# Quantised feed-forward: the rounding of six pairs of input rows on GpSimd, block statistics in PSUM, a padded inner width

## The chip, the cores and the metric

One core of a Trainium2 chip. The time is device time in microseconds of one execution of the whole program on that core; three executions of the kernel before have a median of 720.57 us.

## The reference

Two layers of gated cross-attention and feed-forward on x of 2 x 1024 rows of 256. The change lies in the feed-forward of the first layer, in which both inputs of each product are quantised in blocks of 16 along a row:

```python
def fp4_quant_dequant(x):
    xb = x.reshape(shape[:-1] + (shape[-1] // 16, 16))
    scale = jnp.maximum(jnp.max(jnp.abs(xb), axis=-1, keepdims=True) / 6.0, 1e-12)
    xn = xb / scale
    q = _GRID[jnp.searchsorted(_MID, jnp.abs(xn))] * jnp.sign(xn) * scale
    return q.reshape(shape)

gate = fp4_linear(x, w_gate)          # 256 -> 704
y = fp4_linear(x, w_up)               # 256 -> 704
h = jax.nn.silu(gate) * y
return fp4_linear(h, w_down)          # 704 -> 256, h quantised again

x = x + jnp.tanh(g_xattn[0]) * xattn_0(layernorm(x), ctx)
x = x + jnp.tanh(g_ffn[0]) * ffn_0(layernorm(x))       # this stage
x = x + jnp.tanh(g_xattn[1]) * xattn_1(layernorm(x), ctx)
x = x + jnp.tanh(g_ffn[1]) * ffn_1(layernorm(x))       # mixture of 8 experts
```

## The kernel before

The program is written by hand, one instruction list for each engine, with semaphores between them; the stages are set apart by barriers of all engines. The 2048 rows lie in 16 tiles of 128 rows (x_sb), eight pairs. The stage of the quantised feed-forward begins at barrier 4 and ends at barrier 5, behind which the second attention starts.

A tile goes through the stage so. ScalarE normalises the rows of a pair (f_normalise, L1274). VectorE quantises the pair: f_xscale takes the largest magnitude of each block of 16, divides, and scales the rows (f_ratio, L713 to L716); ScalarE makes the magnitudes (f_xmag, L1280); f_xround rounds in three instructions (f_round, L721 to L723). TensorE transposes a tile of it (f_transpose, L1625) into bank 7 of PSUM, ScalarE takes the high part (f_xhigh), TensorE subtracts it in place (f_xlow, a product with the negative identity, L1630), ScalarE takes the low part (f_xlow). TensorE makes gate and up (f_gate_up, L1423 to L1425: three products for each block, high by high, high by low, low by high) in banks 0 to 3, ScalarE the activation (f_silu, L1299), VectorE the product (f_prod, L771). Then the same quantisation of the 704 inner columns: f_scale (L713 to L716) on VectorE, f_hmag (L1284) on ScalarE, f_hround (L721 to L723) on VectorE. TensorE transposes the inner rows in six blocks, the last of 64 columns (f_h_transpose, banks 4 and 5), ScalarE evicts high and low parts (f_evict, three instructions for each), with f_hlow on TensorE between, TensorE does the down projection (f_down, 18 products, bank 6), VectorE adds the residual (f_residual, L784) and takes moments for the next normalisation (L483).

The work is staggered by hand, in f_step of each engine. In step t, TensorE does gate and up of tile t+1, the inner transposes and the down projection of tile t-1 and the input transposes of tile t+2; VectorE does product, scaling and rounding of tile t, in an even step the scaling of input pair t/2+2 and in an odd step its rounding, and the residual of tile t-1. ScalarE's step is: activation of t+1, high part of t-1, magnitudes of t, high input of t+2, low part of t-1, low input of t+2, and in even steps the magnitudes of an input pair and the normalising of the next. Each engine runs its list in order, so an instruction that waits holds all behind it.

GpSimd has no work in this stage but the inverse deviations at its end, which the second attention waits for. Semaphores count finished tiles; wait() adds a credit that every counter holds from the start.

Of the kernel before, what the change touches and what calls it, by code (L numbers as in the profile page):

```python
# [15 lines left out]
P = 128  # L16
# [54 lines left out]
TIES_DOWN = 1.0 - 2.0 ** -22  # L71
CREDIT = 4
# [45 lines left out]
def build(nc, I, out):  # L118
    with ExitStack() as ctx:
# [6 lines left out]
        def sems(prefix, names):  # L126
# [123 lines left out]
        fs = sb("fs", [P, 2, 2 * D // BLK], F32, ffn)  # L250
        fxT_hi = sb("fxT_hi", [P, 2, KD, P], F32R, ffn)
        fxT_lo = sb("fxT_lo", [P, 2, KD, P], F32R, ffn)
        fh = sb("fh", [P, 2, INTER], F32, ffn)
# [3 lines left out]
        fhs = sb("fhs", [P, 2, INTER // BLK], F32, ffn)  # L257
# [3 lines left out]
        att.close()  # L261

# [53 lines left out]
              "const x0 x1 ctx k v q w1 w2 bias gu up d wg rank eb".split()}  # L316
# [26 lines left out]
        fs_ = sems("f", "xnorm xmag hmag xscaled xq xt xhi xl xlo gate gu silu prod scaled hq ht hthi hl htlo down res")  # L343
# [49 lines left out]
        def _(sp):  # L393
# [50 lines left out]
            sp.dma_start(wg_e[:, :, :], I["L1_ffn_gate"].rearrange("(k p) e -> p k e", p=P)).then_inc(ld["wg"], 16)  # L444
            sp.dma_start(rank[:, :], I["c_rank"]).then_inc(ld["rank"], 16)
# [24 lines left out]
        def _(dve):  # L470
# [283 lines left out]
            def f_xscale(p):  # L754
# [3 lines left out]
                f_ratio(fx[:, :], fa[:, :], fs[:, :, :]).then_inc(fs_["xscaled"], 1)  # L758

            def f_xround(p):  # L760
                wait(dve, fs_["xmag"], p + 1)
                wait(dve, fs_["xt"], 2 * (p - 1))
                f_round(fn[:, p % 2], fa[:, :], fm[:, :], fs[:, :, :]).then_inc(fs_["xq"], 1)

            def f_prod(t, par):
# [5 lines left out]
                dve.tensor_tensor(two(fh[:, par]), two(fth[:, par]), ps[:, 2:4, 0:IH], ALU.mult).then_inc(fs_["prod"], 1)  # L771

            def f_scale(t, par):
                wait(dve, fs_["prod"], t + 1)
                wait(dve, fs_["hq"], t)
                f_ratio(fh[:, par], fha[:, :], fhs[:, :, :]).then_inc(fs_["scaled"], 1)

            def f_hround(t, par):
                wait(dve, fs_["hmag"], t + 1)
                f_round(fh[:, par], fha[:, :], fhm[:, :], fhs[:, :, :]).then_inc(fs_["hq"], 1)  # L780

            def f_residual(t):
                wait(dve, fs_["down"], t + 1)
                dve.scalar_tensor_tensor(out=x_sb[:, t], in0=ps[:, 6, 0:D], scalar=tanh_g[:, 2:3],  # L784
                                         in1=x_sb[:, t], op0=ALU.mult, op1=ALU.add).then_inc(fs_["res"], 1)

            def f_step(t):
                f_prod(t, t % 2)
                f_scale(t, t % 2)
                if t % 2 == 0 and t + 4 < TILES:  # L790
                    f_xscale(t // 2 + 2)
                if t % 2 and t + 3 < TILES:
                    f_xround(t // 2 + 2)
                f_hround(t, t % 2)
                if t:
                    f_residual(t - 1)
                    wait(dve, fs_["res"], t)
                    moments(t - 1)

            for p in range(2):  # L800
                f_xscale(p)
                f_xround(p)
            for t in range(TILES):
                f_step(t)
                if t == EARLY:
                    aggregate(2, last=EARLY)
            f_residual(15)
            wait(dve, fs_["res"], 16)
            moments(15)
# [21 lines left out]
            dve.wait_ge(ld["rank"], 16)  # L831
# [126 lines left out]
        def _(pool):  # L958
# [134 lines left out]
        def _(act):  # L1093
# [192 lines left out]
            def f_xhigh(t, par):  # L1286
                wait(act, fs_["xt"], t + 1)
                wait(act, fs_["gu"], t - 1)
                act.activation(fxT_hi[:, par], ps[:, 7, 0:D].rearrange("p (k n) -> p k n", k=KD), ACT.Copy).then_inc(fs_["xhi"], 1)

            def f_xlow(t, par):

                wait(act, fs_["xl"], t + 1)
                act.activation(fxT_lo[:, par], ps[:, 7, 0:D].rearrange("p (k n) -> p k n", k=KD), ACT.Copy).then_inc(fs_["xlo"], 1)  # L1294
# [607 lines left out]
```

## Time and profile before

| | us |
|---|---|
| median of 3 executions | 720.57 (720.38 to 720.75) |
| the profiled execution, its time | 721.67 |
| the profiled execution, its span | 719.9 |
| TensorE busy (modelled) | 582.6 |
| VectorE busy | 524.5 |
| ScalarE busy | 344.8 |
| GpSimd busy | 270.3 |

The span runs from the first to the last instruction of the profiled execution; 1.8 us of its time lie around it. Matmuls are pipelined and their ends are modelled, so TensorE's busy time is not work at its peak. Busy shares are means over stages with different limits; the stage of the change is a sixth to a quarter of the span, and is read by itself.

### The profile page before, as it was taken

How to read it: one execution, taken by the hardware profiler on the slowest of the kernel's cores; microseconds unless marked ns; L12 is line 12 of the kernel's file. 1: busy time of each engine (PE TensorE's matmuls, PEld its weight loads, DVE VectorE, ACT ScalarE, POOL GpSimd, SP SyncE). 2: the span in 40 equal slices, each digit the busy share in tenths (PEclk: the TensorE clock that was granted, in tenths of full speed). 3: DMA queues.
4: the chain of work that ended last, by engine and by line, in shares of the span. 5: the costliest groups of instructions: out<-in, count | busy, mean ns of one | idle time of the engine just before them, and what ended most of it. 6: DMA issues, size and time to landing. Idle time of an engine off the chain costs nothing.

```text
span 719.9 us, 15611 instructions
## 1 busy us (share of the span) xinstructions
PE 582.6 (81%) x5546; PEld 497.4 (69%) x5546; DVE 524.5 (73%) x1115; ACT 344.8 (48%) x869; POOL 270.3 (38%) x282
## 2 busy tenths in 40 slices
PE   6668999899426899999975899997805999999950
PEld 4257787699423788888864788886703899999940
DVE  6458899578996699999882688986578455445537
ACT  2736677432125545554433567764320655555520
POOL 3547787700200000000010468888323455555420
PEclk9999999999856899999997799999855999999995
DMA  8020000030000000000001400000580222222229
GB/s 234 6 66 2 2 3 2 3 120 1 0 0 0 1 1 1 1 1 1 0 1 30 147 2 3 2 2 3 176 292 24 66 74 79 77 74 82 67 74 314
DMA packets 27731, 36.69 MB, mean 51 GB/s; under 512 B 4156, under 2 KB 22397, under 8 KB 27530
## 3 DMA queue, kind: packets, MB, share of 16 engines
q1 hardware_dynamic: 23914, 25.48, 11.0%
q0 software_dynamic: 3744, 10.23, 4.5%
q8 instruction: 46, 0.75, 0.5%
q14 instruction: 27, 0.22, 0.1%
HBM read 26.39 MB, written 9.31 MB: 50 GB/s over the span
## 4 chain that ended last, share of the span: by engine, by line
PE 30%; DVE 26%; issue 5%; DMA 2%; ACT 2%; POOL 1%; SPq 1%; POOLq 0%; DVEq 0%; ACTq 0%
PE ps L1423 8%; PE ps L1424 7%; PE ps L1425 7%; PE ps L1828 2%; DVE fhs L713 2%; DVE fh L771 2%; DVE smax L598 2%; DVE x_sb L950 2%; PE ps L1539 2%; DVE prob L603 2%; DVE fha L722 2%; DMA el_w<-in_L_ffn_W_dram 1%; DVE fh L723 1%; DVE fha L721 1%; PE ps L1508 1%
## 5 line engine op out<-in xcount | busy, mean ns | idle before, releaser
L980 POOL TENSOR_TENSOR rstd<-mv,eps_col 128x4 f32<-128x4 f32 (+3 forms) x9 | 1.8, 203 | 265.4 <-DVE mv L489 265.4
L1017 POOL TENSOR_TENSOR p_lo<-prob,p_hi 128x616 f16<-128x616 f32 x64 | 87.1, 1361 | 4.0
L478 DVE CAST ehT_hi<-ehid 128x512 fp32r<-128x512 f32 x39 | 16.6, 427 | 62.4 <-ACT ehid L1400 62.4
L1172 ACT ACTIVATE prob<-prob 128x616 f32<-128x616 f32 x64 | 46.0, 718 | 29.4 <-DVE prob L603 29.2
L1011 POOL CAST p_hi<-prob 128x616 f16<-128x616 f32 x64 | 44.6, 696 | 40.7 <-ACT prob L1172 40.5
L1081 POOL DMA_INDIRECT y_rows<-rn,dst_row x39 | 38.7, 992 | 56.3 <-DVE rn L931 56.3
L603 DVE TENSOR_TENSOR prob<-ps,smax 128x308 f32<-128x308 f32 x128 | 55.3, 473 | 2.2
L1180 ACT ACTIVATE pT<-ps 128x512 f32<-128x512 f32 (+1 forms) x96 | 46.5, 520 | 19.0 <-PE ps L1524 18.5
L1077 POOL DMA_INDIRECT rn<-x_rows,src_row x39 | 39.6, 1016 | 34.9 <-DVE dst_row L896 23.3
L1539 PEld LDWEIGHTS ps<-vbd_flat,pT 128*128 128x128 f16 x1600 | 43.3, 96 | 12.8 <-ACT pT L1180 7.3
L1539 PE MATMUL ps<-vbd_flat,pT 128*128 128x34 bf16 (+1 forms) x1600 | 46.1, 182 | 5.5 <-DVE x_sb L627 1.6
L598 DVE TENSOR_REDUCE smax<-ps 128x8 f32<-128x616 f32 x64 | 50.4, 788 | 0.0
L1386 ACT ACTIVATE eh<-ps 128x512 f32<-128x512 f32 x39 | 23.3, 597 | 55.7 <-PE ps L1425 55.6
L1423 PE MATMUL ps<-eh_w,ehT_hi 128*128 x156 | 47.1, 302 | 1.2 <-DVE ehT_lo L479 1.2
L1423 PE MATMUL ps<-wgu_hi,fxT_hi 128*128 128x352 f32 x128 | 46.1, 360 | 0.5 <-ACT fxT_lo L1294 0.5
L1400 ACT ACTIVATE ehid<-ps,eb_now 128x128 f32<-128x128 f32 x156 | 44.2, 366 | 0.9 <-issue 0.9
L1424 PE MATMUL ps<-el_w,ehT_hi 128*128 x156 | 43.9, 281 | 0.0
L1425 PE MATMUL ps<-eh_w,ehT_lo 128*128 x156 | 43.9, 281 | 0.0
L1424 PE MATMUL ps<-wgu_lo,fxT_hi 128*128 128x352 f32 x128 | 42.2, 330 | 0.0
L1425 PE MATMUL ps<-wgu_hi,fxT_lo 128*128 128x352 f32 x128 | 42.1, 329 | 0.0
L1299 ACT ACTIVATE fth<-ps 128x704 f32<-128x704 f32 x16 | 12.1, 758 | 53.5 <-PE ps L1425 53.5
L1423 PE MATMUL ps<-wd_hi,fhT_hi 128*128 128x256 f32 x96 | 31.2, 325 | 6.7 <-ACT fhT_lo L1306 5.4
(300 smaller groups left out, 1945.3 us busy)
## 6 DMA issues: line engine op xcount, KB each, us to landing
el_w<-in_L_ffn_W_dram SPq DMA_DIRECT2D x16, 512.0 KB, 7.3
eh_w<-y_rows SPq DMA_DIRECT2D x16, 256.0 KB, 5.9
x_sb<-in_x_dram SPq DMA_DIRECT2D x4, 512.0 KB, 8.0
x_rows<-rn SPq DMA_DIRECT2D x4, 512.0 KB, 9.2
out_dram<-x_sb SPq DMA_DIRECT2D x16, 128.0 KB, 3.5
stage<-in_L_xattn_W_dram SPq DMA_DIRECT2D x2, 512.0 KB, 4.0
eb<-in_L_ffn_b_dram SPq DMA_DIRECT2D x1, 1024.0 KB, 9.5
w<-in_L_ffn_w_down_dram SPq DMA_DIRECT2D x1, 704.0 KB, 7.6
```

What stands on the lines that cost most here:

```text
L598: ch.link(dve.tensor_reduce(top.rearrange("p (b h) -> p b h", h=HPB), sc, AX.X, ALU.max))
L603: ins = dve.tensor_tensor(dst[:, one].rearrange("p (h m) -> p h m", m=M), sc[:, k], bcast(top[:, k * HPB:(k + 1) * HPB], 2, M), ALU.subtract)
L1011: pool.tensor_copy(p_hi[:, t % 2, c], prob[:, t % 2, c]).then_inc(s["hi"], 1)
L1017: pool.tensor_tensor(p_lo[:, t % 2, c], prob[:, t % 2, c], p_hi[:, t % 2, c], ALU.subtract).then_inc(s["lo"], 1)
L1077: pool.indirect_dma_start(xin[:, j % RING], None, x_rows, bass.IndirectOffsetOnAxis(ap=src_row[:, j:j + 1], axis=0)) .then_inc(xin_at[j % ...
L1172: act.activation(prob[:, par, c], prob[:, par, c], ACT.Exp).then_inc(s["exp"], 1)
L1180: act.activation(dst, ps[:, 4 + g % 2, 0:(c[g + 1] - c[g]) * P // 2], ACT.Copy).then_inc(s["pev"], 1)
L1400: ins = act.activation(ehid[:, j % 2, f], ps[:, 2 + j % 2, f * P:(f + 1) * P], ACT.Relu, bias=eb1_now[:, j % 2, f:f + 1])
L1423: pe.matmul(out, l_hi, r_hi, start=start, stop=False)
L1424: pe.matmul(out, l_hi, r_lo, start=False, stop=False)
L1425: return pe.matmul(out, l_lo, r_hi, start=False, stop=stop)
L1539: ins = pe.matmul(o, pT[:, at], vbd[:, n, b, j, part, 0:w], start=(j == 0 and i == 0), stop=(j == PT - 1 and i == 4), skip_group_check=True)
```

## The change

Five things. (1) The first two pairs of input rows are quantised by VectorE as before (DVE_PAIRS). For the other six VectorE takes only the statistics (f_xstat, in even steps), and GpSimd scales and rounds (f_xquant: one small product, one product over 512 columns; then, after ScalarE's magnitudes, a maximum, an add, a subtraction and a product). fs gets two buffers. (2) The statistics of the inner blocks (fhs) move from SBUF to bank 6 of PSUM; the down projection and the input transposes share bank 7, half each, with waits that keep their openings apart. (3) The inner width is padded from 704 to 768: the last block has 128 rows like the others, with zeros that GpSimd writes once, in fh and in the last rows of the down weights; the evictions and subtractions of the last two blocks become one instruction each. (4) The order of the steps: ScalarE does the magnitudes of tile t behind all evictions of tile t-1; VectorE does the residual of t-1 between the second and the third rounding instruction and the moments of t-2 behind the scaling; TensorE does the input transposes of t+2 directly behind the inner transposes and their subtraction before the last half of the up projection. (5) Two loads far behind this stage share one semaphore.

```diff
+        down_of, xt_of = ps[:, 7, 0:D], ps[:, 7, D:2 * D]
+        fhs = ps[:, 6, 0:2 * (INTER // BLK)].rearrange("p (a n) -> p a n", a=2)
 ...
-            def f_round(v, a, m, s):
+            def f_round(v, a, m, s, between=None):
                 ch.link(dve.scalar_tensor_tensor(out=a, in0=m, scalar=MAGIC, in1=a, op0=ALU.max, op1=ALU.add))
                 ch.link(dve.scalar_tensor_tensor(out=a, in0=m, scalar=MAGIC, in1=a, op0=ALU.max, op1=ALU.subtract))
+                if between is not None:
+                    f_residual(between)
                 return dve.scalar_tensor_tensor(out=v..., in0=a..., scalar=-1.0, in1=bcast(s[:, 0], 2, BLK), op0=ALU.mult, op1=ALU.mult)
 ...
+            def f_xstat(p):
+                wait(dve, fs_["xnorm"], p + 1)
+                wait(dve, fs_["xq"], p - 1)
+                s = fs[:, p % 2]
+                ch.link(dve.tensor_reduce(s[:, 0], ..., AX.X, ALU.max, apply_absolute_value=True))
+                ch.link(dve.tensor_scalar(s[:, 0], s[:, 0], 1.0 / 6.0, 1e-12, ALU.mult, ALU.max))
+                dve.reciprocal(s[:, 1], s[:, 0]).then_inc(fs_["xstat"], 1)
 ...
             def f_step(t):            # VectorE
                 f_prod(t, t % 2)
                 f_scale(t, t % 2)
+                if t >= 2:
+                    wait(dve, fs_["res"], t - 1)
+                    moments(t - 2)
                 if t % 2 == 0 and t + 4 < TILES:
-                    f_xscale(t // 2 + 2)
-                if t % 2 and t + 3 < TILES:
-                    f_xround(t // 2 + 2)
+                    f_xstat(t // 2 + 2)
                 f_hround(t, t % 2)
-                if t:
-                    f_residual(t - 1)
-                    wait(dve, fs_["res"], t)
-                    moments(t - 1)
 ...
+            def f_xquant(p):          # GpSimd
+                pool.wait_ge(fs_["xstat"], p - DVE_PAIRS + 1)
+                wait(pool, fs_["xq"], p)
+                ch.link(pool.tensor_scalar(s[:, 1], s[:, 1], TIES_DOWN, None, ALU.mult))
+                ins = pool.tensor_tensor(blocks(fa[:, :]), blocks(fx[:, :]), bcast(s[:, 1], 2, BLK), ALU.mult)
+                ins.then_inc(fs_["xscaled"], 1)
+                wait(pool, fs_["xmag"], p + 1)
+                ch.link(pool.tensor_scalar(fm[:, :], fm[:, :], MAGIC, None, ALU.max))
+                ch.link(pool.tensor_tensor(fa[:, :], fa[:, :], fm[:, :], ALU.add))
+                ch.link(pool.tensor_tensor(fa[:, :], fa[:, :], fm[:, :], ALU.subtract))
+                wait(pool, fs_["xt"], 2 * (p - 1))
+                pool.tensor_tensor(blocks(fn[:, p % 2]), blocks(fa[:, :]), bcast(s[:, 0], 2, BLK), ALU.mult).then_inc(fs_["xq"], 1)
 ...
                 if t:                 # ScalarE, in f_step
                     wait(act, fs_["down"], t - 2)
-                    f_evict(t - 1, (t - 1) % 2, fs_["ht"], fhT_hi, fs_["hthi"])
-                f_hmag(t)
+                    f_evict(t - 1, (t - 1) % 2, fs_["ht"], fhT_hi, fs_["hthi"], (0,))
                 if t + 2 < TILES:
                     f_xhigh(t + 2, t % 2)
                 if t:
-                    f_evict(t - 1, (t - 1) % 2, fs_["hl"], fhT_lo, fs_["htlo"])
+                    f_evict(t - 1, (t - 1) % 2, fs_["ht"], fhT_hi, fs_["hthi"], (1,))
+                    f_evict(t - 1, (t - 1) % 2, fs_["hl"], fhT_lo, fs_["htlo"], (0,))
                 if t + 2 < TILES:
                     f_xlow(t + 2, t % 2)
+                if t:
+                    f_evict(t - 1, (t - 1) % 2, fs_["hl"], fhT_lo, fs_["htlo"], (1,))
+                f_hmag(t)
 ...
                     f_h_transpose(t - 1, now)      # TensorE, in f_step
+                if t + 2 < TILES:
+                    f_transpose(t + 2)
                 if t + 1 < TILES:
                     f_gate_up(t + 1, new, 1, 0)
                 if t:
                     f_hlow(t - 1, now, 0)
                 if t + 2 < TILES:
-                    f_transpose(t + 2)
+                    f_xlow(t + 2, t % 2)
                 if t + 1 < TILES:
                     f_gate_up(t + 1, new, 1, 1)
                 if t:
                     f_hlow(t - 1, now, 1)
-                if t + 2 < TILES:
-                    f_xlow(t + 2, t % 2)
                 if t:
                     f_down(t - 1, now)
```

## Rows read from the trace of the kernel before

**Rows 1.** Windows, two steady tiles: engines' busy us (instructions), TensorE's granted clock, DMA.

```profile
286.46:304.10 17.64, 16.74 (x110) 15.04 (x109) 16.98 (x28) 8.88 (x23) 0.00 (x0) 1.00 0.01 1
```

**Rows 2.** VectorE in order of time, tiles 12, 13: start, length, line, tiles, [wait].

```profile
348.26 0.87 DVE L771 TENSOR_TENSOR fh<-fth,ps 128x704 f32<-128x704 f32 x1
...
356.79 0.87 DVE L771 TENSOR_TENSOR fh<-fth,ps 128x704 f32<-128x704 f32 x1
...
361.05 0.89 DVE L721 SCALAR_TENSOR_TENSOR fha<-fhm,fha 128x704 f32<-128x704 f32 x1 [0.86 <-ACT fhm L1284]
```

**Rows 3.** VectorE in order of time, one pair of tiles in the steady part.

```profile
298.67 0.68 DVE L713 TENSOR_REDUCE fs<-fx 128x32 f32<-128x512 f32 x1
...
299.98 0.69 DVE L716 SCALAR_TENSOR_TENSOR fa<-fx,fs 128x512 f32<-128x512 f32 x1
300.59 0.88 DVE L721 SCALAR_TENSOR_TENSOR fha<-fhm,fha 128x704 f32<-128x704 f32 x1
...
307.42 0.68 DVE L721 SCALAR_TENSOR_TENSOR fa<-fm,fa 128x512 f32<-128x512 f32 x1
...
309.48 0.88 DVE L721 SCALAR_TENSOR_TENSOR fha<-fhm,fha 128x704 f32<-128x704 f32 x1
```

**Rows 4.** GpSimd's instructions by line and form: count, busy us, mean ns.

```profile
L1002 POOL TENSOR_TENSOR wq_lo<-stage,wq_hi 128x512 fp32r<-128x512 f32 x1 | 1.3, 1255 | 0.0
...
L971 POOL TENSOR_SCALAR pick_no<-count 128x32 f32<-128x32 f32 x1 | 0.3, 330 | 0.1
```

**Rows 5.** TensorE in order of time, one steady tile.

```profile
287.27 0.82 PE L1625 MATMUL ps<-ident,fh 128*128 128x128 f32 x6
287.85 0.40 PE L1423 MATMUL ps<-wgu_hi,fxT_hi 128*128 128x352 f32 x1
...
288.89 0.39 PE L1630 MATMUL ps<-fhT_hi,neg_ident 128*128 128x512 f32 x1
...
291.50 0.39 PE L1423 MATMUL ps<-wd_hi,fhT_hi 128*128 128x256 f32 x1
...
294.01 0.43 PE L1423 MATMUL ps<-wgu_hi,fxT_hi 128*128 128x352 f32 x1
```

**Rows 6.** ScalarE in order of time, an even step's end and the next step.

```profile
300.80 0.64 ACT L1280 ACTIVATE fm<-fa 128x512 f32<-128x512 f32 x1
301.32 1.10 ACT L1274 ACTIVATE fx<-x_sb,shift,rstd 128x256 f32<-128x256 f32 x2
305.11 0.76 ACT L1299 ACTIVATE fth<-ps 128x704 f32<-128x704 f32 x1 [2.69 <-PE ps L1425]
305.77 0.59 ACT L1306 ACTIVATE fhT_hi<-ps 128x512 fp32r<-128x512 f32 x1
...
307.54 0.79 ACT L1284 ACTIVATE fhm<-fha 128x704 f32<-128x704 f32 x1 [0.87 <-DVE fha L716]
308.24 0.36 ACT L1289 ACTIVATE fxT_hi<-ps 128x256 fp32r<-128x256 f32 x1
```

**Rows 7.** GpSimd in order of time, behind the second attention.

```profile
517.30 1.90 POOL L1072 CAST eh_w<-el_w 128x2048 fp32r<-128x2048 f32 x1 [7.09 <-DMA el_w<-in_L_ffn_W_dram]
520.08 3.20 POOL L1072 CAST eh_w<-el_w 128x2048 fp32r<-128x2048 f32 x1 [0.88 <-DMA el_w<-in_L_ffn_W_dram]
```

**Rows 8.** VectorE in order of time, in the preparation and behind the second attention.

```profile
21.57 0.90 DVE L548 TENSOR_TENSOR wq_lo<-stage,wq_hi 128x512 fp32r<-128x512 f32 x1 [2.75 <-ACT wq_hi L1116]
...
519.23 2.29 DVE L826 TENSOR_TENSOR el_w<-el_w,eh_w 128x2048 fp32r<-128x2048 f32 x1 [3.64 <-POOL eh_w L1072]
```

**Rows 9.** TensorE and VectorE in order of time, the stage's end.

```profile
379.40 0.58 PE L1423 MATMUL ps<-wd_hi,fhT_hi 128*128 128x256 f32 x1 [4.54 <-ACT fhT_lo L1306]
...
389.51 0.48 DVE L784 SCALAR_TENSOR_TENSOR x_sb<-ps,tanh_g,x_sb 128x256 f32<-128x256 f32 x1 [4.62 <-PE ps L1425]
...
390.49 0.25 DVE L489 BATCH_NORM_AGGREGATE mv<-bn 128x2 f32<-128x6 f32 x2
```

**Rows 10.** Windows, the stage's end, columns as in rows 1.

```profile
379.40:386.88 7.48, 6.82 (x27) 5.58 (x27) 3.08 (x5) 1.83 (x7) 0.00 (x0) 0.61 0.00 0
```

More of the change, by code:

```diff
@@ L71 @@
 TIES_DOWN = 1.0 - 2.0 ** -22
+DVE_PAIRS = 2
 CREDIT = 4
@@ L315, in build @@
         ld = {n: sem(f"ld_{n}") for n in
-              "const x0 x1 ctx k v q w1 w2 bias gu up d wg rank eb".split()}
+              "const x0 x1 ctx k v q w1 w2 bias gu up d gate eb".split()}
         stored = sem("stored")
@@ L342, in build @@
         fw = sems("fw", "zero ratio mag quant wt hi less lo")
-        fs_ = sems("f", "xnorm xmag hmag xscaled xq xt xhi xl xlo gate gu silu prod scaled hq ht hthi hl htlo down res")
+        fs_ = sems("f", "xnorm xmag hmag xstat xscaled xq xt xhi xl xlo gate gu silu prod scaled hq ht hthi hl htlo down res")
         rt = sems("r", "const xn xt full logit logits_out gates prob both rank spread picked rows meta")
@@ L804, in _ @@
                 f_step(t)
[L805 to L809, printed above, removed]
+            aggregate(2, last=EARLY)
+            wait(dve, fs_["res"], TILES - 1)
+            moments(TILES - 2)
+            f_residual(TILES - 1)
+            wait(dve, fs_["res"], TILES)
+            moments(TILES - 1)
             aggregate(2, first=EARLY)
@@ L830, in _ @@
             dve.wait_ge(rt["logit"], TILES)
-            dve.wait_ge(ld["rank"], 16)
+            dve.wait_ge(ld["gate"], 32)
             E3 = lambda a: a[:, :, :]
@@ L1058, in _ @@
             pool.tensor_scalar(shift1[:, :], shift1[:, :], -1.0, None, ALU.mult).then_inc(rs[1], 1)
-            barrier(pool, 4)
+            pool.wait_ge(rs[1], 2)
+            for w in (wd_hi, wd_lo):
+                ins = pool.memset(two_parts(w[INTER % P:, len(FI) - 1]), 0.0)
+            ins.then_inc(fw["zero"], 1)
+            pool.wait_ge(fw["zero"], 2)
+            barrier(pool, 4)
+            pool.memset(fh[:, :, INTER:], 0.0).then_inc(fw["zero"], 1)
+            def f_xquant(p):
+                s = fs[:, p % 2]
+                blocks = lambda a: a.rearrange("p (g k) -> p g k", k=BLK)
+                pool.wait_ge(fs_["xstat"], p - DVE_PAIRS + 1)
[9 more added lines that the diff above has]
+                pool.tensor_tensor(blocks(fn[:, p % 2]), blocks(fa[:, :]), bcast(s[:, 0], 2, BLK), ALU.mult).then_inc(fs_["xq"], 1)
+            for p in range(DVE_PAIRS, PAIRS):
+                f_xquant(p)
             inverse_deviation(2, 1, last=EARLY)
@@ L1299, in f_silu, with f_evict @@
                 act.activation(fth[:, par].rearrange("p (b n) -> p b n", b=2), ps[:, 0:2, 0:IH], ACT.Silu).then_inc(fs_["silu"], 1)
-            def f_evict(t, par, ready, dst, done):
-                for g in range(2):
+            def f_evict(t, par, ready, dst, done, parts=(0, 1)):
+                for g in parts:
                     wait(act, ready, 2 * t + g + 1)
@@ L1671, in f_xlow @@
                 wait(pe, fs_["xhi"], t + 1)
-                less(ps[:, 7, 0:D], fxT_hi[:, par].rearrange("p k n -> p (k n)")).then_inc(fs_["xl"], 1)
+                less(xt_of, fxT_hi[:, par].rearrange("p k n -> p (k n)")).then_inc(fs_["xl"], 1)
             def f_gate_up(t, par, n, h):
@@ L1697, in f_hlow @@
                 wait(pe, fs_["hthi"], 2 * t + g + 1)
-                if g == 0:
-                    ins = less(ps[:, 4], fhT_hi[:, par, 0:4].rearrange("p j n -> p (j n)"))
-                else:
-                    less(ps[:, 5, 0:P], fhT_hi[:, par, 4])
-                    r = FI[5][1]
-                    ins = less(ps[0:r, 5, P:2 * P], fhT_hi[0:r, par, 5])
+                tiles = range(4 * g, min(4 * g + 4, len(FI)))
+                ins = less(ps[:, 4 + g, 0:len(tiles) * P], fhT_hi[:, par, tiles[0]:tiles[-1] + 1].rearrange("p j n -> p (j n)"))
                 ins.then_inc(fs_["hl"], 1)
@@ L1707, in f_down @@
                 wait(pe, fs_["htlo"], 2 * t + 1)
+                wait(pe, fs_["xlo"], min(t + 4, TILES))
                 wait(pe, fs_["res"], t)
-                for j, (_, r) in enumerate(FI):
+                for j in range(len(FI)):
                     if j == 4:
                         wait(pe, fs_["htlo"], 2 * t + 2)
-                    ins = three(ps[:, 6, 0:D], fhT_hi[0:r, par, j], fhT_lo[0:r, par, j], wd_hi[0:r, j], wd_lo[0:r, j],
+                    ins = three(down_of, fhT_hi[:, par, j], fhT_lo[:, par, j], wd_hi[:, j], wd_lo[:, j],
                                 j == 0, j == len(FI) - 1)
@@ L1774, in _ @@
                 if t == 1:
-                    pe.wait_ge(ld["wg"], 16)
+                    pe.wait_ge(ld["gate"], 32)
                 r_transpose(t)
```

40 lines of the change are left out of this document (20 added, 20 removed).

## The prediction

> **What bounds the kernel now.** I read first the slices of the page for the stage that the diff touches, then its windows, then VectorE's order of time for one pair of tiles, then the other engines' beside it. The stage is the quantised feed-forward, from 227 us to the handover to the second attention at about 392 us. In its steady part two tiles take 17.64 us, and VectorE is busy for 16.98 of them [rows 1]: the reader should see that its instructions stand end to end, while ScalarE is busy for half the time and GpSimd not at all. TensorE is close behind, with 16.74 by its modelled ends [rows 1]. So VectorE sets the pace, with little room under it. From tile 12 on there is no input row left to quantise, VectorE begins to wait (0.86 us for ScalarE's magnitudes), and yet a tile still takes 8.53 us, from product to product (348.26 to 356.79) [rows 2]: by then a chain through three engines is what ends last. What comes off VectorE is therefore worth only the distance to that chain, unless the change shortens the chain too.
>
> **Part by part: the work moved to GpSimd.** Of a pair of input rows VectorE does 1.92 us of statistics and scaling (298.67 to 300.59) and 2.06 us of rounding (307.42 to 309.48); the statistics stay, 1.31 us (298.67 to 299.98) [rows 3]. So 2.67 us a pair leave VectorE, for six pairs: 16.98 becomes 14.3. If nothing else held, a pair would take some 15 us.
>
> GpSimd gets a small product over 32 columns (0.33), four two-input instructions over 512 columns (1.25 each) and one maximum over 512 (0.6, an estimate between 0.33 and 1.25) [rows 4]: about 6 us a pair on an engine that is idle here, and the rows are wanted by TensorE only two tiles later. Their length alone costs nothing; if the pair's six GpSimd instructions took three times that, TensorE would wait for them.
>
> **The reordering: the new chain.** ScalarE now does the evictions of the last inner tile ahead of the magnitudes of this one, VectorE puts the residual between its second and third rounding instruction, TensorE's transposes of the input come earlier. I lay out one tile by rows, with 0 at the start of the six inner transposes. They take 0.58, and a half of the up projection takes 1.04 [rows 5]. That half needs VectorE's product, which starts when VectorE ends the tile before and takes 0.87 [rows 2], so it starts at about 0.8. Then 1.04 for it, some 0.23 and 0.13 for two subtractions, 1.04 for the second half, and the last subtraction ends 0.39 later [rows 5]: 3.6. ScalarE's eviction of 256 columns (0.36, as that of the input's transposes [rows 6]) ends at 4.0, the magnitudes (0.79, starting a little before that end) at 4.8 [rows 6]. VectorE then does its two rounding instructions and the third (0.88 each and some 0.04 between them [rows 3]) and the residual between them (0.48 and the same gap [rows 9]): 8.1, and with 0.06 to TensorE 8.15. Down projection: it starts at 3.4, its 18 products took 2.51 with two switches to 64 rows [rows 5], which the padding removes, and it ends by 5.7, before the residual at 6.6. TensorE then does 2.0 us of gate and waits about 0.6. So a tile takes about **8.15 us** by this chain against 8.82 now; two take 16.3.
>
> VectorE's own order fits into it: from the product, 3.3 us to the end of the scaling, 0.34 of moments, 1.31 of statistics in even tiles, end at 4.85, just when the magnitudes come. No row shows statistics in PSUM. The nearest are the product of 704 columns with one operand there, 0.87 [rows 2], and the rounding of 704 columns from SBUF alone, 0.88 [rows 3]; so I take nothing for the move, and by the same two rows at most 0.1 us a tile either way for five instructions.
>
> The padding of the inner width removes one eviction and one subtraction for each part of a tile; on ScalarE that is off the chain but for the last eviction, which is in the layout above. The zeros are written once by GpSimd while it is idle; TensorE's new wait for them at the start holds twelve warm-up products by an estimated 0.3 us (as the product of 32 columns in [rows 4]), with over 1 us to spare before the first transposes. The merged semaphore of the two gate loads holds nobody.
>
> **The port that two engines share.** This decides the size. GpSimd's cast of 2048 columns took 1.90 us alone and 3.20 when VectorE was inside an instruction with two SBUF operands [rows 7]: 519.23 plus 2.29 is 521.52, and the cast then needed its 1.9 [rows 7, 8]. The other way round, VectorE's subtraction of 512 columns took 0.90 [rows 8] against 0.68 for one of that width here [rows 3]. So one of them waits for the whole of the other's instruction. The statistics in PSUM take two of VectorE's inner instructions out of this; the first two rounding instructions still read two SBUF tensors. In an even tile GpSimd is told to begin at 4.85, plus 0.15: the first rounding instruction has just started. The small product waits for its end (5.8) and takes 0.3, then the 512-column product meets the second rounding instruction and waits until 7.0; it ends at 8.25. ScalarE waits for it, in order, ahead of everything of the next tile: magnitudes of the input (0.52), normalising the next pair (1.02), the activation of the gate (0.66) [rows 6], then the eviction of 512 columns starts at 10.5 and ends at 11.1. TensorE wanted it at about 10.3: it loses 0.8 to 0.9, and the odd tile takes 9.0. The even tile takes 8.15 to 8.45, by who gets the port between the two rounding instructions. Pair: 17.4 to 17.6, against 17.64. I take **17.5**.
>
> The Trainium skill, page "SBUF — State Buffer", section "Who interferes with whom", states this as a rule: a VectorE instruction with two SBUF inputs contends with a GpSimd instruction that reads SBUF, and whichever issues first keeps the pair of ports for the whole instruction. The trace agrees (1.90 against 3.20). By that rule, which lets an instruction with one SBUF input run free, the statistics in PSUM are what makes the move possible at all, and the two rounding instructions that still read SBUF twice are what speaks against it: with the rule 714.6, as summed below; without it the first rival.
>
> **Sum, with the port shared.** Five pairs at 17.64 - 17.5 = 0.14: 0.7. The sixth has no normalising behind it, so ScalarE is hardly late: 1.1. Tiles 12 to 15 and the end: from the product of tile 12 to the last statistics it takes 42.5 us now (348.26 to 390.74 [rows 2, 9]). After: three tiles at 8.15, 8.15 and 7.9 (the last without input), 24.2. Then the last inner tile: today TensorE sits 4.54 us before the down projection of tile 14 [rows 9], because ScalarE does the magnitudes of tile 15 first, and the clock granted in the next 7.48 us is 0.61, the lower level, 1.2 GHz, for most of it [rows 10]. In the new order that down projection runs at 2.4 us of the layout, hidden under VectorE; the last inner rows are ready at 7.4, then transposes, evictions, subtractions and 18 products to 12.1, residual, moments and statistics to 13.5. At the lower clock that last run would cost up to 2.5 more; TensorE idles 2.8 us before it, less than today. I take 14.1. So 42.5 becomes 38.3: 4.2. Together 0.7 + 1.1 + 4.2 = **6.0 us**. The profiled execution has a span of 719.9 and a time of 721.67; its time would be 715.7. Against the median of 720.57 that is **714.6 us**.
>
> **Rivals.** (1) *The port does not collide*: GpSimd gets through before or beside the rounding. For it: VectorE could be a little later than I place it. Against: GpSimd and the first rounding are released by the same VectorE instruction. Then a pair is 16.35: 6 x 1.29 = 7.7, with 4.2 gives 11.9: 708.7. (2) *GpSimd holds the port against VectorE*: the 512-column product gets in between the two rounding instructions (1.25 on the chain of every even tile, pair 18.0), and the add, subtract and product that follow meet the odd tile's first rounding instruction too (up to another 1.25). Pair 19.2: 6 x 1.6 = 9.6 lost less 4.2 gives 726. It turns slower from pairs of 18.34 on, since 4.2 us over six pairs is 0.7. For it: the 0.90 of [rows 8]. Against: the rounding instruction is queued first, and by my layout GpSimd's second part ends at 13.7, with the odd rounding from 14.1. (3) *It brings nothing that can be measured*: the chain is some 0.4 us longer a tile than laid out (ScalarE now has all the evictions ahead of the magnitudes) and the clock falls at the end: pairs at 18.0, end gain 2: 720.7.
>
> **How the numbers follow.** A measurement of this kernel tells about 0.2% from no change, 1.4 us. Port shared as laid out 0.58, 712.5 to 717; no collision 0.23, 707.5 to 711; GpSimd against VectorE 0.10; no change 0.09. Faster 0.81, same 0.09, slower 0.10. The range reaches from the second case to the edge of the third: 707.5 to 719.5.
>
> **What would show it.** After: VectorE with gaps ahead of its rounding; odd tiles of about 9.0 and even of 8.2 to 8.5; GpSimd's first 512-column product at about 2 us instead of 1.25 and starting under a rounding instruction; ScalarE's magnitudes of the input waiting for GpSimd; after tile 12 tiles of 8.15; no 4.5 us hole of TensorE at the end. Even and odd tiles both at 8.2 would be the first rival; rounding instructions of 1.3 us or more the second. I am wrong outright if the first-to-second rounding gap or the clock makes tiles without GpSimd work longer than 8.5.

## The result, and the profile after

The changed kernel takes 709.77 us (median of four executions, 708.87 to 710.36) against 720.53 for the kernel before on the same chip: ratio 0.9849, 95% interval 0.9832 to 0.9866. The profiled execution has a time of 708.87 and a span of 706.9, 13.0 less than before.

I measure the stage in both traces from VectorE's first product to the end of the last statistics. Before: 243.27 to 390.74, 147.47 us. After: 240.44 to 378.27, 137.83 us. So 9.64 us come from the stage, against the 6.0 forecast. Most of the rest of the 13.0 lies ahead of the stage and is looked at below (run 10). The stage's parts are: six pairs, from VectorE's product of tile 0 to that of tile 12; tiles 12 to 14, on to the product of tile 15; and the last tile, from there to the end of the last statistics.

| us | before | after | gain | forecast |
|---|---|---|---|---|
| six pairs | 104.99 | 99.10 | 5.89 | 1.8 |
| of it one steady pair | 17.64 | 16.60 | 1.04 | 0.14 |
| tiles 12 to 14 | 26.40 | 23.24 | 3.16 | 2.2 |
| last tile | 16.08 | 15.49 | 0.59 | 2.0 |

The first row is the windows' view of a steady pair, as [rows 1]; then the stretch from the inner transposes of tile 14 to the end of its down projection, and the whole last tile, to be read beside [rows 10]; the last line is the whole last tile of the kernel before:

```profile
256.71:273.31 16.60, 15.46 (x106) 14.43 (x106) 14.52 (x25) 9.11 (x20) 7.55 (x6) 1.00 0.00 1
362.92:369.42 6.50, 5.45 (x26) 4.72 (x26) 5.30 (x8) 2.54 (x5) 0.00 (x0) 0.74 0.00 1
362.78:378.27 15.49, 10.63 (x52) 9.09 (x52) 9.13 (x30) 4.28 (x9) 2.83 (x2) 0.78 0.00 1
...
374.66:390.74 16.08, 9.61 (x47) 7.88 (x46) 7.99 (x16) 3.42 (x10) 2.83 (x2) 0.79 0.01 1
```

VectorE now has 14.52 us of work in 16.60 (before 16.98 in 17.64), GpSimd 7.55 where it had none, and TensorE's granted clock still falls at the end (0.74, 0.78), as it did in the last tile before (0.79).

A tile with no GpSimd beside it, tile 13, in order of time. VectorE first (the chain from product to product, as [rows 2]), then TensorE's transposes and two subtractions (as [rows 5]), then ScalarE's last eviction and its magnitudes:

```profile
347.33 0.88 DVE L785 TENSOR_TENSOR fh<-fth,ps 128x704 f32<-128x704 f32 x1
...
352.08 0.89 DVE L724 SCALAR_TENSOR_TENSOR fha<-fhm,fha 128x704 f32<-128x704 f32 x1 [0.96 <-ACT fhm L1321]
...
355.13 0.88 DVE L785 TENSOR_TENSOR fh<-fth,ps 128x704 f32<-128x704 f32 x1
```

```profile
347.47 0.87 PE L1663 MATMUL ps<-ident,fh 128*128 128x128 f32 x6 [0.19 <-DVE fh L728]
349.38 0.39 PE L1668 MATMUL ps<-fhT_hi,neg_ident 128*128 128x512 f32 x1
350.68 0.28 PE L1668 MATMUL ps<-fhT_hi,neg_ident 128*128 128x256 f32 x1
```

```profile
350.99 0.38 ACT L1345 ACTIVATE fhT_lo<-ps 128x256 fp32r<-128x256 f32 x1 [0.31 <-PE ps L1668]
351.27 0.78 ACT L1321 ACTIVATE fhm<-fha 128x704 f32<-128x704 f32 x1
```

Product to product takes 7.80 us, where the layout had 8.15; a tile like this one is called free below. VectorE waits 0.96 for the magnitudes, which wait for the last eviction: the chain is the one laid out, only shorter.

A pair with GpSimd beside it (even tile from 273.31, odd from 281.19): GpSimd, then VectorE's two rounding instructions of the even tile and the first of the odd one, then ScalarE's two magnitudes and TensorE's late subtraction:

```profile
278.38 0.80 POOL L1086 TENSOR_SCALAR fs<-fs 128x32 f32<-128x32 f32 x1 [7.98 <-DVE fs L772]
279.26 1.62 POOL L1087 TENSOR_TENSOR fa<-fx,fs 128x512 f32<-128x512 f32 x1
281.63 1.49 POOL L1090 TENSOR_SCALAR fm<-fm 128x512 f32<-128x512 f32 x1 [0.75 <-ACT fm L1317]
283.21 1.28 POOL L1091 TENSOR_TENSOR fa<-fa,fm 128x512 f32<-128x512 f32 x1
...
285.95 1.07 POOL L1094 TENSOR_TENSOR fn<-fa,fs 128x512 f32<-128x512 f32 x1
```

```profile
278.21 0.83 DVE L724 SCALAR_TENSOR_TENSOR fha<-fhm,fha 128x704 f32<-128x704 f32 x1
279.07 0.89 DVE L725 SCALAR_TENSOR_TENSOR fha<-fhm,fha 128x704 f32<-128x704 f32 x1
...
286.57 1.19 DVE L724 SCALAR_TENSOR_TENSOR fha<-fhm,fha 128x704 f32<-128x704 f32 x1 [1.59 <-ACT fhm L1321]
```

```profile
280.92 0.63 ACT L1317 ACTIVATE fm<-fa 128x512 f32<-128x512 f32 x1 [2.90 <-POOL fa L1087]
...
285.75 0.78 ACT L1321 ACTIVATE fhm<-fha 128x704 f32<-128x704 f32 x1
```

```profile
283.71 0.50 PE L1668 MATMUL ps<-fhT_hi,neg_ident 128*128 128x512 f32 x1 [0.32 <-ACT fhT_hi L1343]
```

The even tile takes 7.88, the odd one 8.72. GpSimd starts under the first rounding instruction, its small product takes 0.80 instead of 0.33 [rows 4], its 512-column product 1.62. ScalarE stands 2.90 us waiting for it, and is late with the odd tile's evictions. The odd tile's first subtraction comes 2.38 after the start of its inner transposes (281.33) instead of 1.91, its magnitudes 4.42 after it instead of 3.80. Then VectorE's first rounding takes 1.19 instead of 0.89; it begins beside GpSimd's last product and ends 0.74 after it (287.02). The 0.62 and the 0.30 are the difference between 8.72 and a free tile, 7.80.

### The profile page after: what moved, and what is told of

Its sections match the earlier page's. It is cut to its first block, busy times and chain, and to the rows that moved or that the text cites. A ratio compares the mean times of both kernels' runs of the same rounds, so it can differ in the third digit from the quotient of the medians.

```text
span 706.9 us, 15584 instructions
## 1 busy us (share of the span) xinstructions
PE 574.1 (81%) x5530; PEld 498.0 (70%) x5530; DVE 511.7 (72%) x1091; ACT 345.8 (49%) x837; POOL 316.2 (45%) x321
## 4 chain that ended last, share of the span: by engine, by line
PE 33%; DVE 19%; issue 5%; ACT 4%; POOL 3%; DMA 2%; SPq 1%; POOLq 0%; DVEq 0%; ACTq 0%
PE ps L1461 8%; PE ps L1462 7%; PE ps L1463 7%; PE ps L1865 2%; DVE smax L601 2%; PE ps L1577 2%; DVE prob L606 2%; DVE x_sb L962 2%; DVE fha L724 1%; DVE fha L725 1%; DVE fh L728 1%; PE ps L1546 1%; PE ps L1842 1%; POOL fa L1087 1%; PE ps L1668 1%
## 5 line engine op out<-in xcount | busy, mean ns | idle before, releaser
L1461 PE MATMUL ps<-wgu_hi,fxT_hi 128*128 128x352 f32 x128 | 43.8, 342 | 0.0
L1562 PE MATMUL ps<-ident_h,p_hi 128*128 128x128 f16 x320 | 29.0, 223 | 5.0 <-POOL p_hi L1023 5.0
L1086 POOL TENSOR_SCALAR fs<-fs 128x32 f32<-128x32 f32 x6 | 4.8, 804 | 60.6 <-DVE fs L772 60.6
```

Source lines behind the costliest of these rows:

```text
L1461: pe.matmul(out, l_hi, r_hi, start=start, stop=False)
```

## The experiments

All parts are in us, from the profiled execution of each; the ratio is to the kernel before on the same chip, with its 95% interval. The stage of a run is the sum of its six pairs, tiles 12 to 14 and last tile. Run 1 leaves out most of the quantising of the rows that GpSimd has; all others do the whole work.

| kernel | pair | six pairs | tiles 12 to 14 | last tile | stage | ratio |
|---|---|---|---|---|---|---|
| before | 17.64 | 104.99 | 26.40 | 16.08 | 147.47 | 1 |
| after | 16.60 | 99.10 | 23.24 | 15.49 | 137.83 | 0.9849 (0.9832 to 0.9866) |
| 1 GpSimd short | 15.68 | 93.56 | 23.22 | 17.15 | 133.93 | 0.9795 (0.9746 to 0.9844) |
| 2 statistics in SBUF | 17.17 | 102.70 | 23.29 | 16.40 | 142.39 | 0.9943 (0.9913 to 0.9973) |
| 3 all pairs on VectorE | 17.46 | 104.61 | 23.24 | 16.30 | 144.15 | 0.9946 (0.9912 to 0.9980) |
| 4 old order | 17.93 | 105.99 | 27.12 | 15.27 | 148.38 | 1.0013 (0.9985 to 1.0042) |
| 5 earlier statistics | 15.97 | 94.94 | 23.25 | 16.31 | 134.50 | 0.9828 (0.9789 to 0.9867) |
| 6 late magnitudes | 17.27 | 102.89 | 23.24 | 16.39 | 142.52 | 0.9944 (0.9911 to 0.9977) |
| 7 products of ones | 16.58 | 99.04 | 23.23 | 13.76 | 136.03 | 0.9828 (0.9787 to 0.9870) |
| 8 = 5 and 7 | 15.97 | 94.95 | 23.23 | 13.75 | 131.93 | 0.9807 (0.9770 to 0.9844) |
| 9 after, again | 16.59 | 99.00 | 23.23 | 16.13 | 138.36 | 0.9847 (0.9811 to 0.9883) |
| 10 before, again | 17.64 | 104.98 | 26.38 | 15.64 | 147.00 | 0.9979 (0.9948 to 1.0011) |
| 11 = 8, normalising first | 15.67 | 93.48 | 23.23 | 15.27 | 131.98 | 0.9781 (0.9742 to 0.9820) |
| 12 = 11, more products | 15.68 | 93.49 | 23.23 | 13.76 | 130.48 | 0.9765 (0.9732 to 0.9798) |

**1. GpSimd short: what the shared port costs.**

```diff
-ins = pool.tensor_tensor(blocks(fa[:, :]), blocks(fx[:, :]), bcast(s[:, 1], 2, BLK), ALU.mult)
+ins = pool.tensor_tensor(blocks(fa[:, 0:BLK]), blocks(fx[:, 0:BLK]), bcast(s[:, 1, 0:1], 2, BLK), ALU.mult)
...
```

> GpSimd quantises only the first block of 16 columns of the pairs 2 to 7; the rest of their rows is left out. Everything else stands as in the changed kernel. Theory A (the shared port): the steady pair is the free chain of 7.8 us a tile (15.6 to 15.7 a pair) plus about 0.9 us that GpSimd's 512-column instructions add by holding or being held at the port; with them gone six pairs fall from 99.1 to about 94, the whole to 704 to 705.5 us, ScalarE's magnitudes of the input wait for nothing. Theory B (GpSimd is beside everything, the steady pair of 16.6 is a chain of the other three engines): pair stays 16.4 to 16.6, time 709 to 710.5 us.

Measured 703.26 us (702.79 to 706.34), 0.7 below what A expected. GpSimd and ScalarE behind it, then the windows of a pair:

```profile
275.23 0.80 POOL L1086 TENSOR_SCALAR fs<-fs 128x32 f32<-128x32 f32 x1 [12.12 <-DVE fs L772]
276.11 0.77 POOL L1087 TENSOR_TENSOR fa<-fx,fs 128x16 f32<-128x16 f32 x1
...
276.92 0.63 ACT L1317 ACTIVATE fm<-fa 128x512 f32<-128x512 f32 x1 [2.04 <-POOL fa L1087]
```

```profile
254.48:270.16 15.68, 15.20 (x106) 14.47 (x106) 14.24 (x25) 9.02 (x20) 2.48 (x6) 1.00 0.00 1
```

Pair 15.68 (7.88 and 7.80), nearly two free tiles: theory A. GpSimd's length beside VectorE costs 0.92 us a pair and 5.5 us in all. A product over 16 columns still takes 0.77 beside the second rounding (which ends at 276.81), where GpSimd's next ones, beside no rounding, take 0.21 to 0.25; so these times are waiting and not work. ScalarE was expected to wait for nothing; it waits 2.04 us, at no cost in time, where the 2.90 of the changed kernel has one. The last tile is the longest of all, 17.15; see 7.

**2. Statistics back in SBUF.**

```diff
+fhs = sb("fhs", [P, 2, INTER // BLK], F32, ffn)
...
-fhs = ps[:, 6, 0:2 * (INTER // BLK)].rearrange("p (a n) -> p a n", a=2)
```

> The inner blocks' statistics lie in SBUF again, as in the kernel before; everything else as in the changed kernel. Theory A (the port is held by a VectorE instruction with two SBUF inputs): the scaling of 704 columns becomes a third such instruction in every tile, and in odd tiles it falls beside GpSimd's add and subtract; 0.3 to 1.3 us a pair are lost, 711.5 to 717.5 us. Theory B (where the statistics lie does not matter, since GpSimd is late only at the rounding): the reduce and the small steps are 0.04 us a tile shorter, 709.0 to 710 us.

Measured 714.50 us (712.75 to 718.21). GpSimd's add and subtract, and VectorE's instructions beside them in an odd tile, with the third rounding of the even tile ahead of it:

```profile
266.97 1.28 POOL L1091 TENSOR_TENSOR fa<-fa,fm 128x512 f32<-128x512 f32 x1
268.33 1.29 POOL L1092 TENSOR_TENSOR fa<-fa,fm 128x512 f32<-128x512 f32 x1
```

```profile
264.15 1.24 DVE L728 SCALAR_TENSOR_TENSOR fh<-fha,fhs 128x704 f32<-128x704 f32 x1
...
267.14 1.15 DVE L717 TENSOR_SCALAR fhs<-fhs 128x44 f32<-128x44 f32 x1
...
268.79 1.58 DVE L719 SCALAR_TENSOR_TENSOR fha<-fh,fhs 128x704 f32<-128x704 f32 x1
```

Theory A. The scaling takes 1.58 instead of 0.89, because the subtract holds the port until 269.62; the third rounding of the even tile takes 1.24. The statistics in PSUM are worth 0.57 us a pair, 3.6 in the six: over half of what the six pairs gain. Without them the move still gains 0.47 a pair (17.17 against 17.64).

**3 and 4. The order without the move, the move without the order.** In 3 VectorE quantises all pairs; in 4 ScalarE's, TensorE's and the residual's order is that of before. The padding and the statistics in PSUM stay in both. The edit of 3:

```diff
-                    f_xstat(t // 2 + 2)
+                    f_xscale(t // 2 + 2)
+                if t % 2 and t + 3 < TILES:
+                    f_xround(t // 2 + 2)
```

> VectorE scales and rounds the input rows of all pairs again, GpSimd none; the new order on ScalarE, TensorE and VectorE, the padding and the statistics in PSUM stay. Theory A (VectorE's length and the chain both hold; the move is worth what VectorE carries above the chain): VectorE is full again with about 17.0 us of work a pair, pair 17.1 to 17.4, end of the stage as in the changed kernel; 6 pairs cost 3.5 to 5 us more, 713.3 to 715 us. Theory B (the order alone gave the gain): 709 to 710.5 us.

> GpSimd keeps the six pairs, the padding and the statistics in PSUM stay; the order of ScalarE, TensorE's transposes and VectorE's residual is that of the kernel before. Theory A (chain through three engines): the chain of before is back, 8.5 us a tile, 17.0 a pair and up to 1 us more with the port; the end of the stage takes its 42.5 us again: 717 to 722 us. Theory B (VectorE alone set the pace, so its relief is the gain): pairs of 16.6 or less, and only the end comes back: 711 to 714 us.

Measured 714.83 (712.61 to 718.71) and 720.37 us (717.65 to 723.63): A in both, though in 3 the six pairs cost 5.5 more than in the changed kernel, where A had 3.5 to 5. In 3 the windows of a pair show VectorE full again, with 16.87 of 17.46:

```profile
266.85:284.31 17.46, 15.21 (x106) 14.48 (x106) 16.87 (x29) 9.30 (x19) 0.00 (x0) 1.00 0.00 1
```

In the six pairs the order alone brings 0.4 us, the move alone loses 1.0, both together bring 5.9. The two bounds were 17.0 (VectorE [rows 1]) and 17.1 (chain, 2 x 8.53 [rows 2]) a pair, and taking away one leaves the other. The end is the order's alone: 23.24 in 3, 27.12 in 4. One thing makes 4 a little worse than the old order was: ScalarE and TensorE in a tile without GpSimd there,

```profile
361.61 0.40 ACT L1331 ACTIVATE fxT_lo<-ps 128x256 fp32r<-128x256 f32 x1
```

```profile
362.11 0.36 PE L1458 MATMUL ps<-wd_hi,fhT_hi 128*128 128x256 f32 x1 [0.69 <-ACT fhT_lo L1345]
```

With the down projection and the input transposes in one bank, the projection waits for the input's low part, which that order evicts last (until 362.01; the part of the inner rows that the row names was done at 361.74): a tile takes 8.97, where before took 8.53. So 4 tells that the move alone brings nothing here, and not exactly how much it would bring in two banks, which wasn't run.

**5. Statistics of the input a tile earlier.**

```diff
-                if t % 2 == 0 and t + 4 < TILES:
-                    f_xstat(t // 2 + 2)
+                if t % 2 and t + 3 < TILES - 2:
+                    f_xstat(t // 2 + 3)
...
+            f_xstat(DVE_PAIRS)
             for t in range(TILES):
```

> The statistics of an input pair come one tile earlier (odd tiles instead of even), so that GpSimd's first part ends a tile before ScalarE asks for it, and its second part starts behind VectorE's rounding. All work is done. Theory A (the pair of 16.6 us is the free chain of 7.8 us a tile plus 0.9 us that TensorE and VectorE lose by GpSimd's part being late and by one blocked rounding): ScalarE's magnitudes of the input wait for nothing, pair 15.6 to 15.9, six pairs 94 to 95.5 instead of 99.1, time 704 to 706 us. Theory B (what costs is GpSimd's work being anywhere beside VectorE, not when): the collisions only move, pair 16.4 to 17, 708.5 to 712 us.

Measured 706.89 us (703.67 to 710.85), pair 15.97: A in kind, the pair 0.07 and the median 0.9 above what it expected. ScalarE no longer waits, and odd tiles take 7.89. But even tiles take 8.08; GpSimd's maximum and VectorE's second rounding there:

```profile
276.74 1.67 POOL L1091 TENSOR_SCALAR fm<-fm 128x512 f32<-128x512 f32 x1 [5.62 <-ACT fm L1318]
```

```profile
277.10 1.18 DVE L725 SCALAR_TENSOR_TENSOR fha<-fhm,fha 128x704 f32<-128x704 f32 x1
```

**6. ScalarE's magnitudes of the input in the odd tile: GpSimd first.**

```diff
                 f_hmag(t)
-                if t % 2 == 0 and t + 4 < TILES:
-                    f_xmag(t // 2 + 2)
-                    if t + 6 < TILES:
-                        f_normalise(t // 2 + 3)
+                if t % 2 and t + 5 < TILES:
+                    f_normalise(t // 2 + 3)
...
                     f_evict(t - 1, (t - 1) % 2, fs_["ht"], fhT_hi, fs_["hthi"], (1,))
+                    if t % 2 and t + 3 < TILES:
+                        f_xmag(t // 2 + 2)
```

> ScalarE takes the magnitudes of the input pair in the odd tile, between two evictions, and normalises the next pair after the odd tile's magnitudes; the statistics stay where they are. Theory A (whoever issues first keeps the port for the whole instruction, on either side): TensorE no longer waits for a late eviction (0.5 us a pair less), but GpSimd's add now starts just ahead of VectorE's first rounding of the odd tile and holds it back by up to 1.3 us, and its subtract the second one: odd tiles of 8.7 to 10, pair 16.5 to 18, 709 to 718 us. Theory B (only GpSimd waits for VectorE, never VectorE for long): pair 15.7 to 16.1, 704 to 707 us.

Measured 717.30 us (710.49 to 718.83), pair 17.27, odd tiles of 9.39 to 9.41: A. GpSimd's add and subtract, VectorE's first and second rounding:

```profile
272.59 1.29 POOL L1091 TENSOR_TENSOR fa<-fa,fm 128x512 f32<-128x512 f32 x1
273.96 1.82 POOL L1092 TENSOR_TENSOR fa<-fa,fm 128x512 f32<-128x512 f32 x1
```

```profile
273.12 1.51 DVE L724 SCALAR_TENSOR_TENSOR fha<-fhm,fha 128x704 f32<-128x704 f32 x1 [0.96 <-ACT fhm L1321]
274.66 1.87 DVE L725 SCALAR_TENSOR_TENSOR fha<-fhm,fha 128x704 f32<-128x704 f32 x1
```

By these rows they take turns. The add was first, so the first rounding takes 1.51; the subtract, queued behind it, takes 1.82; the second rounding waits for that and takes 1.87. Together 1.6 us of a tile's chain. This is the second rival of the prediction, brought about by moving two of ScalarE's steps: the same work costs 0 (run 11), 0.9 or 1.6 us a pair, by when it comes and who is first.

**7 and 8. The clock at the end.** TensorE does products of ones, into a free bank, in the two gaps ahead of the last two rows of inner transposes.

```diff
-            for t in range(TILES):
+            for t in range(TILES - 1):
                 f_step(t)
+            wait(pe, fs_["silu"], TILES)
+            keep_warm(0, 8)
+            f_step(TILES - 1)
+            keep_warm(0, 5)
             f_h_transpose(15, 1)
```

> TensorE does 8 and 5 products of ones into a free bank in the two idle stretches ahead of the last two rows of inner transposes (2.17 and 1.45 us in the changed kernel); nothing else is changed. Theory A (the last tile takes 15.5 us instead of the 13.5 of the layout because the clock is at its lower level): products of 256 columns stay 0.28 us long there, from the last product of VectorE to the end of the statistics 13.7 to 14.5 us, time 707.5 to 709 us. Theory B (the chain of the last tile is longer than laid out whatever the clock): 15.3 to 16 us, time 709 to 711 us.

> Both edits at once, the earlier statistics and the products of ones ahead of the last rows, and TensorE's wait for the zeros behind its first products instead of ahead of the warm-up. Theory A of both: six pairs 94 to 95.5, last tile 13.7 to 14.5, head 0.2 shorter; 702 to 704.5 us. If either falls, its part is missing: 704 to 707 without the clock, 707 to 709.5 without the port.

Measured 706.96 (706.38 to 708.43) and 704.44 us (701.60 to 708.56). The last tile in the windows of run 1 (no products of ones), then of run 7:

```profile
356.08:373.23 17.15, 12.50 (x52) 10.47 (x52) 9.14 (x30) 4.17 (x9) 2.83 (x2) 0.60 0.00 0
```

```profile
362.55:376.31 13.76, 8.98 (x57) 6.85 (x57) 9.13 (x30) 4.28 (x9) 2.83 (x2) 1.00 0.00 1
```

The first median is 0.5 below what A of 7 expected, the second within. At a granted clock of 1.00 the last tile takes 13.76 us, near the 13.5 of the layout; at 0.60 (mostly the lower level, 1.2 GHz) 17.15; the changed kernel's two profiles lie between, 0.78 with 15.49 and 0.70 with 16.13. Theory A of 7. In 8 pair and last tile are those of 5 and 7: the two gains add up. Run 8, and 11 and 12 after it, also hold TensorE's wait for the zeros back behind its first products; VectorE's first product comes at 241.03, within the spread of the other runs, so the 0.2 us expected of that can't be told.

**9 and 10. The two kernels again.**

> The changed kernel itself, beside the two others of this call, to read its spread and the part of the time ahead of the stage. Theory A (what the stage does not explain of the gain, about 3 us ahead of its first product in the profiled executions, differs from execution to execution and is none of the change): first product between 239 and 244 us, the stage again 137 to 139.5 us, time 707 to 712 us. Theory B (the change moved something ahead of the stage): first product within 1 us of 240.4.

> The kernel before itself. Theory A (what lies ahead of the stage differs from execution to execution): its first product may come at 239 to 241 us here as it does in the changed kernel, the stage takes 147 to 148 us whatever that is, time 716 to 722 us. Theory B (the change moved something ahead of the stage): first product at 243 to 244 us.

Measured 709.21 (708.34 to 709.94) and 717.06 us (714.97 to 721.55). The stage repeats within 0.6 us. Ahead of it: the first product comes at 240.75 and 240.13. The first fits both theories, the second only A; so the 2.83 us by which it was earlier in the first profile of after need no change to come about. The first 34 us of the kernel before, in its two profiles, in the windows:

```profile
0.00:34.00 34.00, 22.70 (x88) 12.36 (x88) 19.20 (x84) 16.44 (x56) 14.56 (x29) 1.00 0.45 127
```

```profile
0.00:34.00 34.00, 20.68 (x98) 11.95 (x98) 21.12 (x93) 17.46 (x58) 14.53 (x29) 0.78 0.46 135
```

One kernel, two beginnings: in the second VectorE has done 93 instructions by then instead of 84, and everything behind it comes 3 us earlier, though the granted clock is lower. Runs 6 and 12 began like the first. What decides it I did not find; the ten timings of the changed kernel lie within 2.0 us (708.34 to 710.36), those of the kernel before between 714.97 and 724.84, and whether the change has a part in that stays open. It is why medians of single kernels here are known to 1 or 2 us only, and why the table goes by the stage.

**11 and 12. Normalising ahead of the magnitudes.** Both have the edits of 8 as well.

```diff
-                    f_xmag(t // 2 + 2)
                     if t + 6 < TILES:
+                        wait(act, fs_["xscaled"], t // 2 + 3)
                         f_normalise(t // 2 + 3)
+                    f_xmag(t // 2 + 2)
```

> As the run with the earlier statistics and the products of ones, but ScalarE normalises the next pair ahead of the magnitudes of this one, so that GpSimd's maximum starts a microsecond later. Theory A (the 8.08 us of the even tile there, against 7.8 to 7.9, come from GpSimd's maximum, which holds back VectorE's second rounding by 0.29 us): that rounding takes 0.89 again, even tile 7.8, pair 15.7, six pairs 93.6 instead of 94.95, time 1 to 1.5 us below that run, 702.5 to 703.5 us by medians. Theory B (the 0.29 us are the other engines' chain, or the next GpSimd instruction takes the maximum's place): pair stays 15.9 to 16.0, no difference.

> As the run before it (earlier statistics, normalising ahead of the magnitudes, products of ones), with 10 products of ones instead of 5 ahead of the last row of transposes, where TensorE still stood idle for 1.27 us and the clock fell behind it. Theory A (the idle stretch is what the clock follows): granted clock 1.00 up to the last down projection, last tile 13.7 to 13.9 us instead of 15.3, six pairs 93.5 as before; 701 to 703 us. Theory B (the clock falls here whatever TensorE does in the gap): last tile 15 us or more, 703 to 704.5 us.

Measured 703.83 (702.98 to 707.55) and 703.59 us (699.76 to 704.53). In 11 the second rounding and GpSimd's maximum:

```profile
275.91 0.89 DVE L725 SCALAR_TENSOR_TENSOR fha<-fhm,fha 128x704 f32<-128x704 f32 x1
```

```profile
276.54 1.62 POOL L1091 TENSOR_SCALAR fm<-fm 128x512 f32<-128x512 f32 x1 [6.60 <-ACT fm L1318]
```

The maximum now comes near the rounding's end: 0.89 again, even tiles of 7.80, pair 15.67. In these pairs nothing of GpSimd's work is left on the chain, with all of it done; in the sixth, which has no normalising to put ahead, the rounding takes 1.18 as in 5, and the pair 15.87. The expected time was missed by 0.3 us, since the clock fell in the last tile here in spite of the products (granted 0.89, 15.27 us). Run 12, with 10 products in the second gap, holds 1.00 and 13.76 us. Its median is 0.6 above what I expected; the profiled execution began like the first of the two of run 10 (first product at 243.02). Run 12 is the fastest by the stage, 130.48 us: 17.0 below the kernel before and 7.4 below the changed one; its ratio of 0.9765 lies below that of the changed kernel in either comparison, 0.9849 and 0.9847, with intervals that do not meet.

## Why the prediction was right, and where its steps were off

The forecast was 714.6 in a range of 707.5 to 719.5, with 0.81 for faster; the time is 709.8. Of the 10.8 us between the medians 9.6 are the stage's in the profiles, 3.6 more than the sum had. The gain is real and the mechanism of the likeliest case is the one at work: the port is shared, GpSimd is late, ScalarE waits for it (2.90 us, of which the 2.04 in run 1 would be free), odd tiles are the long ones, and beyond tile 12 the new chain sets the pace. The time fell where the first rival stood (708.7, no collision), but not for its reason. With no collision the pair is 15.67 (runs 1 and 11), and the pair of 16.60 is a collided one. That the time lies in the range is in part luck: the range reached down to a rival that is not what happened. Three terms were off.

- *The free chain, 8.15 a tile, measured 7.80.* In tile 13, from the start of the inner transposes: the last subtraction ends at 3.5 instead of 3.6 (256 columns, 0.28 long; I took the 0.39 of 512 columns); eviction and magnitudes overlap a little more, and the magnitudes end at 4.58 instead of 4.8; the residual occupies VectorE for 0.40 up to the next instruction, where I added 0.52. Each is about 0.1, all on one side; in the last two I took the length of a row and added a gap where the trace lets the next instruction start before the row's end. Of the 0.90 by which the steady pair was forecast too long (17.5 for 16.60) this is 0.63 (16.3 for 15.67), and in tiles 12 to 14 it is 1.0 us.
- *The port's price, 1.2 a pair, measured 0.93.* Most of the 0.27 is a slip in my sum: tiles of 9.0 and of 8.15 to 8.45 make 17.15 to 17.45, not the 17.4 to 17.6 from which I took 17.5; from their middle, 17.3, the price is 1.0. Within it two errors nearly cancel. I let the 512-column product begin anew when the second rounding ends, 1.25 long; it ended 0.92 after it. So TensorE's first subtraction was 0.47 late and not 0.8 to 0.9. Against that stands the 0.30 by which GpSimd's last product holds back the odd tile's rounding, which I had only in the second rival. From the start of the even tile's inner transposes (273.45), GpSimd's first product ended at 7.43, laid out at 8.25; but its maximum, estimated at 0.6, took 1.49, so the last product ended at 13.57, nearly as laid out (13.7), and the odd tile's rounding, laid out from 14.1, came at 13.12 already.
- *The last tile, 14.1, measured 15.49 (16.13 in run 9).* The layout of 13.5 was right (13.76 at full clock), the clock's share was not: 0.6 assumed of "up to 2.5"; the runs show 1.7 to 3.4. I argued that TensorE idles less than before (2.8 in the layout, 2.17 and 1.45 in the trace, instead of 4.54), and took that for most of the cure. It wasn't: the granted clock of the last tile is 0.78, where it was 0.79.

The first two made the forecast gain too small, the third too large: 1.8 and 2.2 forecast for six pairs and three tiles became 5.89 and 3.16, 2.0 for the last tile became 0.59. The price of nothing for the statistics in PSUM holds: 0.90 and 0.21 for the reduce and the small step against 0.89 and 0.19. That they are what makes the move possible at all was too strong: by run 2 they are worth 0.57 of the 1.04 us that a steady pair gains.

## What to carry to other kernels

When two bounds lie close together (17.0 and 17.1 us here), price them together: the order alone brought 0.4 us, the move alone, as far as run 4 tells, nothing, both 5.9. When work goes to an engine that shares a port, place it in time beside the other engine's instructions, and look for the lines of issue order that put its start behind their end; here (runs 5 and 11) they were worth 5.6 us in the six pairs, nearly as much again as the whole change (5.9). A layout by hand should use start-to-start distances of rows of the same width, not lengths and gaps.

## What the runs showed of the hardware that I had not expected

- A VectorE instruction with one input and 44 columns waited for GpSimd in run 2: 1.15 us instead of 0.19, beside a GpSimd add that ends at 268.25; the same instruction with its operands in PSUM takes 0.21. The Trainium skill, page "SBUF — State Buffer", section "Who interferes with whom", excepts from the one-input rule those operations that may use both ports for one tensor when their operands meet the conditions, `tensor_scalar` among them. The run agrees with that, and I had left the exception out.
- By the rows of run 6 the port is passed to and fro: the first in line holds it, and the engine that waits gets it next, even when the holder has another instruction ready. The same section of the Trainium skill says that the first to issue keeps the pair for a whole instruction. For the add and subtract of run 6 the rows agree. The maximum of run 5 does not: already begun, it cost VectorE's second rounding only 0.29 us of its 1.67, and the rounding ended (278.28) before the maximum did (278.41), which I cannot account for.
- GpSimd's product of 512 columns, when it met a VectorE instruction with two inputs in SBUF, ended 0.92 us after that instruction: the first product of a pair in the changed kernel (280.88 behind 279.96), the last one in run 2 (271.29 behind 270.37) and run 6 (277.45 behind 276.53). With nothing beside it the last one takes 1.07. So a part of it seems to be done during the wait; no run here shows which.
- GpSimd's maximum with a constant over 512 columns takes 1.49 us with one input, longer than its additions with two (1.28 to 1.30).
